# Expert slots: register reads of the slot table gathered ahead, and weight loads of every slot made unconditional

**Trace summary.** How to read it: one execution, slowest core, us unless ns; L and a number is a source line. 1 busy time by engine, 2 the same in 40 slices (tenths; PEclk the granted TensorE clock), 3 DMA queues, 4 the chain that set the end, 5 groups by cost and what they waited for, 6 DMA issues and landing times.

```text
span 1118.8 us, 21575 instructions
## 1 busy us (share of the span) xinstructions
PE 872.9 (78%) x6119; PEld 788.7 (70%) x6119; DVE 686.1 (61%) x2676; ACT 441.3 (39%) x1086; POOL 433.6 (39%) x464
## 2 busy tenths in 40 slices
PE   5999989788768986889759887789868888776720
PEld 2869979677658875778759776688757888666620
DVE  6838898578523764776756767577647766342212
ACT  3334444323134542544433453354344455243300
POOL 3101101603200553635637263564546365550046
PEclk8999999999879988889979998899989999899965
DMA  9991000201133333424333363244444533464122
GB/s 298 416 338 42 39 38 4 74 38 57 72 104 117 115 102 114 143 85 126 112 93 107 122 192 101 82 137 147 131 127 137 161 98 102 139 195 130 48 59 73
DMA packets 117703, 134.66 MB, mean 120 GB/s; under 512 B 14560, under 2 KB 89424, under 8 KB 117584
## 3 DMA queue, kind: packets, MB, share of 16 engines
q1 hardware_dynamic: 104056, 107.01, 30.0%
q0 software_dynamic: 12288, 25.19, 7.3%
q10 hardware_dynamic: 1240, 1.08, 0.4%
HBM read 136.49 MB, written 58.74 MB: 175 GB/s over the span
## 4 chain that ended last, share of the span: by engine, by line
PE 43%; DVE 18%; SPq 16%; issue 11%; DMA 7%; POOL 3%; ACT 2%; DVEq 0%; POOLq 0%
PE bank L1720 11%; SPq L470 10%; PE bank L1595 8%; DMA xs<-xs_d 5%; PE bank L1705 3%; PE bank L1772 2%; PE bank L1706 2%; PE bank L1707 2%; SPq L507 2%; PE bank L1584 2%; PE bank L1586 2%; PE bank L1585 2%; SPq L488 2%; PE bank L1686 2%; PE bank L1601 2%
## 5 line engine op out<-in xcount | busy, mean ns | idle before, releaser
L611 ACT ACTIVATE hid<-bank,wb 128x256 f32<-128x256 f32 x456 | 179.8, 473 | 301.0 <-PE bank L1707 300.9
L769 POOL DMA_INDIRECT w<-ys_d,idx x192 | 185.1, 964 | 195.3 <-DMA ys_d<-ysb 139.6
L1720 PE MATMUL bank<-wb,hid 128*128 128x128 f32 x1824 | 241.2, 289 | 6.7 <-issue 6.2
L1720 PEld LDWEIGHTS bank<-wb,hid 128*128 128x128 f32 x1824 | 231.7, 204 | 17.7 <-issue 15.8
L777 POOL DMA_INDIRECT xs_d<-xh,idx x192 | 188.3, 981 | 113.4 <-issue 51.7
L1705 PE MATMUL bank<-xT_hi,wb 128*128 128x256 f32 x456 | 145.4, 319 | 26.2 <-issue 19.0
L1222 DVE TENSOR_TENSOR xT_lo<-bank,xT_hi 128x256 fp32r<-128x256 f32 x114 | 47.4, 420 | 165.6 <-ACT xT_hi L618 145.3
L1706 PE MATMUL bank<-xT_hi,wb 128*128 128x256 f32 x456 | 135.7, 298 | 0.0
L1707 PE MATMUL bank<-xT_lo,wb 128*128 128x256 f32 x456 | 135.3, 297 | 0.0
L593 ACT ACTIVATE hid<-bank,bias 128x512 f32<-128x512 f32 x128 | 85.1, 687 | 118.7 <-PE bank L1586 118.4
L1233 DVE TENSOR_TENSOR ysb<-bank,wb 128x256 f32<-128x256 f32 x114 | 48.1, 422 | 134.2 <-PE bank L1720 73.1
(11 more groups left out here) (275 smaller groups left out, 1432.7 us busy)
## 6 DMA issues: line engine op xcount, KB each, us to landing
wb<-pk_d SPq DMA_DIRECT2D x114, 514.0 KB
wb<-pk_d SPq DMA_DIRECT2D x114, 320.0 KB
xs<-xs_d SPq DMA_DIRECT2D x114, 128.0 KB, 2.4
ys_d<-ysb SPq DMA_DIRECT2D x114, 128.0 KB
xs_d<-xs SPq DMA_DIRECT2D x2, 4608.0 KB, 27.1
ys_d<-xs SPq DMA_DIRECT2D x2, 4608.0 KB, 34.6
pk_d<-wb SPq DMA_DIRECT2D x12, 512.0 KB, 3.0
raw<-in_L_ffn_w SPq DMA_DIRECT2D x4, 1024.0 KB, 7.7
```

The source lines that it names most:

```text
L611: ins = A.activation(hid[s % 2][:, f, 0:W], bank[(2 * s + i) % NH_PS][:, (f % 2) * W:(f % 2 + 1) * W], ACT.Gelu, bias=wb1[s % 2][:, 2 * F ...
L769: G.indirect_dma_start(out=gy[:, t % RING, k], out_offset=None, in_=ys_d[r % 2][:, :], in_offset=bass.IndirectOffsetOnAxis(ap=idx[r % 2][: ...
L1720: ins = T.matmul(ys_ps[:, t * D:(t + 1) * D], hid[s % 2][:, f, t * P:(t + 1) * P], wb2[s % 2][:, f * D:(f + 1) * D], start=(f == 0), stop= ...
```

**Timings so far.**

| what | before |
|---|---|
| time, median of 3 runs | 1116.7 us (1113.78 to 1118.56) |
| profiled execution: its time, its span | 1120.55 us, 1118.8 us |
| PE busy, DVE busy | 872.9 us (78%), 686.1 us (61%) |
| POOL busy, ACT busy | 433.6 us (39%), 441.3 us (39%) |
| share of the chain that ended last: PE, DVE, SP's queue, DMA | 43%, 18%, 16%, 7% |
| of that chain, SP's queue at L470 (the register read) | 10% |
| DMA engines, 580 to 720 us: mean busy share, rate | 0.38, 117 GB/s |
| same, 850 to 990 us | 0.45, 136 GB/s |
| granted TensorE clock, 440 to 580, 720 to 850 us | 0.88, 0.94 |
| bytes moved by SP's transfer queue (q1) | 107.01 MB |
| longest single wait of PE for `xs`: 300 to 320 us, and in the stretches that hold the five later phase starts | 13.7 us; 4.6, 5.9, 5.5, 4.6, 4.5 us |

**Reference program.**

```python
def _moe_layer(x, rw, rb, g, b, w1, b1, w2, b2):
    logits = jnp.einsum('bsh,he->bse', x, rw) + rb
    probs = jax.nn.softmax(logits, axis=-1)
    vals, idx = jax.lax.top_k(probs, K)                     # K = 2 of E = 4
    vals = vals / vals.sum(axis=-1, keepdims=True)
    ...                                                     # xe: normalised x, times g, plus b
    h = jax.nn.gelu(jnp.einsum('ebsh,ehf->ebsf', xe, w1) + b1[:, None, None, :], approximate=False)
    y = jnp.einsum('ebsf,efh->ebsh', h, w2) + b2[:, None, None, :]
    expert_out = x[None] + y
    comb = jnp.einsum('bsk,bske->bse', vals, jax.nn.one_hot(idx, E, dtype=x.dtype))
    return jnp.einsum('bse,ebsh->bsh', comb, expert_out)
...
for l in range(L):                                          # L = 4, H = 128, F = 512
    x = _moe_layer(x, router_w[l], router_b[l], ln_g[l], ln_b[l], w1[l], b1[l], w2[l], b2[l])
x = x + _L0_attn_ref(xn, ...) + _L0_ffn_ref(xn, ...)
```

**Modification.** Before, each of the four issues of a slot reads the table itself: one value for the rows and for the store, two (expert and flag) for each weight transfer, six reads a slot. After, row and expert are read once per slot, into registers kept in a dictionary, at the head of the iteration three slots earlier; the reads use another call, without the run-time bounds check. The flag is neither written nor read, and both weight transfers of every slot move their data. The wait for the next phase's table moves with the reads, from in front of the first weight transfer of slot 0 to the head of that iteration.

```diff
--- before.py
+++ after.py
@@ -465,29 +465,37 @@
                 sp.wait_ge(dve_pack, m + 1)
                 sp.dma_start(pk1_d[m, :, 0:2 * F], wb1[m % 2][:, 0:2 * F].bitcast(fp32)).then_inc(st_pk[m % 2], 16)
 
-            def entry(s, what, top):
+            entries = {}
+
+            def fetch(s):
+
                 p, k = divmod(s, NS)
-                return sp.value_load(tab[p % 2][0:1, k, what:what + 1], min_val=0, max_val=top)
+                if k == 0:
+                    sp.wait_ge(dve_tab, p + 1)
+                (row,) = read(tab[p % 2][0:1, k, 0:1], ROWS - W)
+                (e,) = read(tab[p % 2][0:1, k, 1:2], E - 1)
+                entries[s] = row, e
+
+            def read(cells, top):
+                return nc.values_load_multi_w_load_instructions(
+                    cells, engines=(mybir.EngineType.SP,), min_val=0, max_val=top,
+                    skip_runtime_bounds_check_because="the counts of a half's tokens bound its table")[1]
 
             def load_wb1(s):
                 p = s // NS
-                if s % NS == 0:
-                    sp.wait_ge(dve_tab, p + 1)
                 if s >= 2:
                     sp.wait_ge(act_gelu, 2 * s - 2)
-                e, new = entry(s, 1, E - 1), entry(s, 2, 1)
+                row, e = entries[s]
                 sp.dma_start(wb1[s % 2][:].bitcast(fp32),
-                             pk1_d[p // 2 * E:p // 2 * E + E][bass.ds(e, 1)].rearrange("o p f -> p (o f)"),
-                             cond=(new != 0)).then_inc(ld_wb1[s % 2], 16)
+                             pk1_d[p // 2 * E:p // 2 * E + E][bass.ds(e, 1)].rearrange("o p f -> p (o f)")).then_inc(ld_wb1[s % 2], 16)
 
             def load_wb2(s):
                 p = s // NS
                 if s >= 2:
                     sp.wait_ge(dve_ys, s - 1)
-                e, new = entry(s, 1, E - 1), entry(s, 2, 1)
+                row, e = entries[s]
                 sp.dma_start(wb2[s % 2][:],
-                             pk2_d[p // 2 * E:p // 2 * E + E][bass.ds(e, 1)].rearrange("o p f -> p (o f)"),
-                             cond=(new != 0)).then_inc(ld_wb2[s % 2], 16)
+                             pk2_d[p // 2 * E:p // 2 * E + E][bass.ds(e, 1)].rearrange("o p f -> p (o f)")).then_inc(ld_wb2[s % 2], 16)
 
             def load_xs(s):
                 p = s // NS
@@ -495,7 +503,7 @@
                     sp.wait_ge(scat[p % 2], 16 * 2 * HT * (p // 2 + 1))
                 if s >= 3:
                     sp.wait_ge(pe_tx, s - 2)
-                row = entry(s, 0, ROWS - W)
+                row, e = entries[s]
                 sp.dma_start(xs[:, s % 3],
                              xs_d[p % 2][bass.ds(row, W), :].rearrange("(t p) h -> p t h", p=P)
                              ).then_inc(ld_xs[s % 3], 16)
@@ -503,7 +511,7 @@
             def store_y(s):
                 p = s // NS
                 sp.wait_ge(dve_ys, s + 1)
-                row = entry(s, 0, ROWS - W)
+                row, e = entries.pop(s)
                 sp.dma_start(ys_d[p % 2][bass.ds(row, W), :].rearrange("(t p) h -> p t h", p=P),
                              ysb[:, s % 3]).then_inc(st_y[s % 3], 16)
 
@@ -515,6 +523,8 @@
             for i in range(2):
                 sp.wait_ge(st_pk[i], 16 * ((L - 1) * E // 2))
             sp.wait_ge(ld_pk2, 16 * (2 * (L - 1) * E + 1))
+            for s in range(3):
+                fetch(s)
             load_wb1(0)
             load_wb2(0)
             load_wb1(1)
@@ -527,6 +537,8 @@
                 load_wb1(g0 + 2)
                 for k in range(NS):
                     g = g0 + k
+                    if g + 3 < NP * NS:
+                        fetch(g + 3)
                     if k > 0:
                         store_y(g - 1)
                         if g + 1 < NP * NS:
@@ -1207,7 +1219,6 @@
                 own(V.tensor_reduce(t_e[:], t_ge[:], X, ALU.add))
                 own(V.tensor_tensor(t_rows[:], t_ge[:], t_skip[:].unsqueeze(1).to_broadcast([1, NS, E - 1]), ALU.mult))
                 own.wait(own.n - 1)
-                own(V.tensor_tensor(tab[r % 2][:, 2:NS, 2], t_e[:, 2:NS], t_e[:, 0:NS - 2], ALU.not_equal))
                 own(V.tensor_copy(tab[r % 2][:, :, 1], t_e[:]))
                 own.wait()
                 own(V.tensor_reduce(t_row[:], t_rows[:], X, ALU.add))
```

**Estimate beforehand.** The prediction took PE and SP's one queue, in turn, to bound the slots. From 1116.7 us it took 34 us of waits and 5 us at phase starts, added 9 us for traffic, and gave 1088 us, range 1060 to 1112 us.

**Outcome.** New time over old: 0.9606, so faster.

| what | before | after |
|---|---|---|
| time, median of 4 runs each | 1116.39 us (1113.78 to 1118.56) | 1073.21 us (1068.83 to 1073.85) |
| ratio after to before, 95% interval | | 0.9606 (0.9573 to 0.9639) |
| span of the profiled execution | 1118.8 us | 1067.1 us |
| granted TensorE clock, mean | 0.907 | 0.914 |
| PE busy; instructions of the kernel | 872.9 us; 21575 | 859.8 us; 19170 |

The medians differ by 43.2 us.

What follows compares the result with a forecast made beforehand.

Steps and rivals of the forecast that it cites:

- The bound: In the slots, PE and SP's one queue bind in turn; PE waits 95.0 us for the rows after 300 us.
- at about 0.7 us a read: SP's queue per slot: four of six reads and both conditions gone, 2.8 us off 5.54 us; some 3.3 us left.
- The share of the waits that comes back: PE's waits for rows within phases: 60% of 56 us gained, 34 us, since DVE and PE's own work come up behind.
- the charge for the traffic: Added weight loads on SP's queue: rows land 1.3 us later in two slots of three, mostly covered; 9 us charged.
- The starts of phases: Five later phase starts, 25.1 us of waits for rows: two reads less save about 1 us each, 5 us.
- The traffic: SP's queue: unconditional weight loads add some 57 MB; DMA share goes from about 0.4 to about 0.6.
- The reading behind the charge: Kernel before: rows took 3.80 us to land with weight loads ahead and not 2.48 us, so 1.3 us later.
- The other side: In 66 slots with newly moving weights, rows land 1.3 us later uncovered: 86 against 39 us, near 1164 us; slower 0.08.

**Why the prediction was right, and where not.**

**The bound was named rightly.** The prediction said that SP's single queue, which reads a slot's row and expert into registers and issues its four transfers, runs late, and that PE's wait for the rows is the price. The waits show it: PE waited 95.0 us for the rows before and 37.2 us after, and SP's queue went from 16% of the chain that ended last to 2%. The main cause of the 43 us (1116.4 to 1073.2 us) is that the queue's own work in a slot became shorter than the slots of PE, DVE and ACT: it took 5.54 us before and takes about 2.7 us after, while the last slots of the kernel after follow one another in 3.5 to 4.3 us.

**What the prediction left out: the run-time check.** It put the whole relief down to four of six reads dropped and two conditions dropped, "at about 0.7 us a read", and came to 3.3 us a slot. For what it counted that is right. With just that done and the check of the reads kept, a slot of the queue without a pause took 3.33 us, and the kernel 1074.03 us against 1120.04 us, ratio 0.9585 (0.9526 to 0.9645). The 0.7 us hold more than a read, which comes to 0.55 us from one to the next; the rest is the register work of the two conditions, about 0.25 us each. But a checked read is a load of 272 ns, register work of 147 ns and an assertion of 18 ns, and without the last two it comes to 0.29 us. The change left them out as well, and that is the step that failed: the prediction has no term for it. With all six reads and both conditions kept in place, and only the check left out, a slot of the queue took 4.00 us, and the kernel 1074.25 us against 1120.04 us, ratio 0.9581 (0.9519 to 0.9643). So there are two causes, each enough for most of the gain. That the missing one did little harm to the forecast was luck: once the late queue is down at about the pace of the engines, a second relief has little to add.

**The share of the waits that comes back: about right, net.** The prediction took 34 us of the 56 us that PE waited for rows within phases as gained, with DVE's and PE's own work coming up behind. Nearly all 56 us of waits for rows went, to about 4 us, and what came up behind was the first hidden matmul of a slot, which waited 19.0 us before and 39.7 us after. Net that is 52 - 21 = 31 us, and it holds the cost of the added traffic already. In the kernel with the reads ahead and the conditions kept, which has none of that traffic, 1.5 us of waits for rows were left within the phases and the first hidden matmul waited 40.1 us, net 34 us. Looking at one such wait of 1.70 us (timeline of the kernel after: start us, us, engine, line, what, and in brackets the idle time before):

```profile
839.91 1.28 ACT L574 ACT_TABLE_LOAD   x1
...
841.32 1.55 ACT L623 ACTIVATE hid<-bank,wb 128x256 f32<-128x256 f32 x4
...
842.75 0.39 ACT L630 CAST xT_hi<-bank 128x256 fp32r<-128x256 f32 x1
843.00 0.41 ACT L633 COPY rT<-bank 128x256 f32<-128x256 f32 x1
...
843.44 0.42 DVE L1233 TENSOR_TENSOR xT_lo<-bank,xT_hi 128x256 fp32r<-128x256 f32 x1 [0.38 <-ACT rT L633]
...
843.97 0.36 PE L1716 MATMUL bank<-xT_hi,wb 128*128 128x256 f32 x1 [1.70 <-issue]
```

ACT goes from the attention's exponential back to GELU, loads its table for 1.28 us, runs four GELUs, and only then copies the next rows; DVE and PE follow. A second wait, of 2.03 us, had the same table load ahead of it. Of the 28 waits, 15, with 24.7 of the 39.7 us, have such a load starting within the 5 us before them; what holds the other 13 is not shown. The load agrees with the Trainium skill ("ScalarE: Activation LUTs", "What ACT_TABLE_LOAD costs"), which measures about 1283 ns; of the drain of about 1380 ns that it adds to a switch nothing is seen here, since the next activation starts at 841.21 us, 0.02 us after the load's end.

**Where the missing 15 us are.** The prediction said 1088 us (its terms, 1116.7 - 34 - 5 + 9, make 1086.7 us), and 1073.2 us were measured. Some 5 us are the charge for the traffic, below. For the rest it had no term: in the profiled pair PE's busy time fell by 13 us (872.9 to 859.8 us). Of this, 3.6 us fell before 310 us, where the change does nothing, and the kernel with the check kept had 869.7 us at nearly the same time, 1074.5 us. Whether these 13 us belong to the change stays open.

**The starts of phases: 5 us predicted, 6 us found** (25.1 us to 18.9 us).

**The traffic: the size was right, the price about half.** The prediction added some 57 MB and saw the DMA share go to 0.6; it was 58.1 MB, and 0.65 to 0.68 in the middle phases and 0.80 in the last. It charged 9 us. With most weight bytes left out (79.66 MB in SP's queue and not 165.10 MB) and the same issues kept, the kernel took 1065.17 us and after itself 1069.45 us, measured side by side: 4.3 us, seen in the last phase. On the old queue, which issues late, the added traffic cost 11.8 us (1131.87 against 1120.04 us), and PE's waits for weights rose from 6.5 to 21.8 us. The rows do land later, in the last phase after 3.6 to 5.7 us and not 2.0 to 2.2 us (the loads on the chain that ended last, but for the first of the phase), but they are asked for 1.13 us after the store's issue and not 2.82 us after it.

**The reading behind the charge does not hold.** The prediction took two landings of rows, 2.48 us without and 3.80 us with weight loads ahead, for the price of 1.3 us a slot. The queue's timeline of the kernel before shows that both had a load of the second weights, 320 KB, issued 1.1 us ahead of them (first the faster one, at 621.39 us, then the slower one, at 664.59 us):

```profile
617.02 0.35 SPq L479 DMA_DIRECT2D wb<-pk_d  x1
620.28 0.35 SPq L488 DMA_DIRECT2D wb<-pk_d  x1
...
660.34 0.09 SPq L479 DMA_DIRECT2D wb<-pk_d  x1
663.43 0.36 SPq L488 DMA_DIRECT2D wb<-pk_d  x1
```

The first weights (L479) ahead of the faster one moved their data (0.35 us on the queue), and those ahead of the slower one were skipped (0.09 us). So these two landings do not show the price; that a charge of the right order came out of them was luck. Around the slower one POOL was scattering rows to DRAM (an issue every 1.3 us from 662.33 us on), and around the faster one it issued nothing; whether that made it slower is not shown.

**The other side did not come.** The prediction's way to a slower kernel, near 1164 us, needs the later landing of the rows to reach PE in each of 66 slots, and PE's waits for rows within the phases fell to about 4 us.

**What the change gives away.** With the reads ahead and the conditions and the flag kept, the kernel took 1067.49 us, and SP's queue held 1% of the chain that ended last. The kernel after took 1073.21 us and 1069.45 us in its two sets of runs, so the unconditional loads cost some 2 to 6 us and buy nothing in time.

**What to carry to other kernels.**

When one queue issues all transfers of a loop, add up what it does in a turn without pauses, register work included, and compare that with the pace of the engines: as long as it is longer, every tenth of a microsecond counts, and once it is shorter, little does, so two savings do not add up (here 46 us from either alone, and 53 us from both together, without the added traffic). Price a register read by its instructions, not by the gap it stands in; here the check was half of it. Bytes are cheap as long as the request is early: 58 MB more cost 11.8 us on the late queue, and 85 MB cost 4.3 us on the one with slack.

**What the runs showed of the hardware.**

- A read of one number from SBUF into a register of SP took 271 ns (median of 228), and its run-time check 147 + 18 ns and the gaps around them: 0.55 us from read to read with the check and 0.29 us without.
- A weight transfer whose condition fails still occupies the queue for 0.08 to 0.10 us, one that moves data for about 0.35 us. The register work of a condition took another 0.24 us ahead of it (1.97 us against 1.73 us from the store's issue to that of the second weights). The semaphore of a skipped transfer counts all the same: in the kernel before PE waits for 16 counts in each slot, moved or skipped, and the kernel runs to its end.
- At a DMA share of 0.80 (251 GB/s, last phase) five of the six loads of 128 KB on the chain that ended last took 3.6 to 5.7 us from issue to landing and the first of the phase 2.4 us, and at 0.41 (122 GB/s) four such loads took 2.0 to 2.2 us.
